# One step less between transposing the weights and using them in a shared-key attention stage

## The chip, the cores and the metric

The kernel runs on one core of one Trainium2 chip. The metric is the device time of one execution in microseconds; several runs are made and the median is given. Lower is better.

## The reference

The kernel is a decoder of two layers on x of shape (2, 512, 256) in float32. Layer 0 has a Mamba-like mixer, a cross attention with 16 heads and a mixture of eight experts. Layer 1 has the attention that this case is about, a hard cross attention and another mixture of experts. The attention of layer 1 has 8 query heads of width 128 and one key head and one value head shared by all of them, over 512 positions, without a mask and without a scale:

```
Q = einsum('bnd,hdk->bhnk', x, proj_q)      # x is layer-normalised; 2 batches, 8 heads, 512 x 128
K = einsum('bmd,dk->bmk', x, proj_k)
V = einsum('bmd,dv->bmv', x, proj_v)
logits = einsum('bhnk,bmk->bhnm', Q, K)
weights = softmax(logits, axis=-1)
O = einsum('bhnm,bmv->bhnv', weights, V)
Y = einsum('bhnv,hdv->bnd', O, proj_o)
```

## The kernel before, in words

The whole decoder is one program of six stages, one after the other. Each stage is written out as five instruction streams, one per engine, that wait for each other by semaphores; each engine works through its stream in order. The change is in the fourth stage, `shared_kv_stage`.

The factors of most products are kept as two parts, high and low, of type fp32r. A product of two such numbers is three matmuls (`products`, L2003): high by high, high by low, low by high. So ACT copies each result out of PSUM as the high part, and DVE subtracts it from the PSUM bank to get the low part.

After the keys and values are made, the stage runs a loop that is pipelined by hand. A unit n is one head of one batch, so there are `UN` = 16 units; a unit has `TB` = 4 query tiles of 128 rows, so there are `G` = 64 tiles, numbered g, with n, qt = divmod(g, 4). All engines run the same step counter g from 0 to `STEPS`. In step g:

- PE (L2085 to L2098) makes the scores of tile g (128 x 512, L2041), in steps with qt 0 and 1 half each of the next unit's queries (L2032), the four transposes of the normalised weights of tile g - `LAG`, with `LAG` = 3 (L2050), then one of the four output parts of an earlier unit (L2059) and one of the four projection parts of a unit before that (L2070). Which parts is told by `output_part(g)` and `projection_part(g)`.
- DVE (L1938 to L1948) makes the low part of a unit's output (`low_output`, L1912) in the step after its fourth output part; the row maximum of tile g and its negative (L1894, L1896); the inverse of the row sum of tile g-1 (L1903); the low part of the transposed tile g-4 (`low_transposes`, L1919); and at qt 2 the low part of the next queries (L1907). In one step it also adds the finished projection of batch 0 to X and takes its statistics (`take_output(0)`, L1922).
- ACT (L1984 to L1998) copies the high part of the transposed tile g-4 (L1980), makes the exponential with the row sum of tile g (L1992), at qt 1 copies the next queries (L1967), and at the end of the step with a unit's fourth output part copies the unit's output (`take_o`, L1973).
- POOL (L1857) multiplies the exponentials of tile g by the inverse sum (L1861).

The output of unit v (`output`, L2059) accumulates in PSUM bank 5 over the four key tiles m. Each part needs the transposed weights of all four query tiles of the unit, which is why its first part waits for `pt_ready` to reach 4(v+1), that is for the unit's last `low_transposes`; and for `o_ready` to reach v, so that bank 5 has been read. The first projection part of a unit waits for `o_ready` to reach v+1.

The transposed weights lie in two buffers by unit (PT[n % 2]), as do the queries and the outputs. Scores lie in banks 0 and 1, transposes in 2 and 3, queries in 4, projections in 6 and 7.

Of the kernel before, what the change touches and what calls it, by code (L numbers as in the profile page):

```python
# [19 lines left out]
TB = S // P  # L20
# [1748 lines left out]
def shared_kv_stage(nc, ctx, sh, A):  # L1769
# [3 lines left out]
    H, DK = 8, 128  # L1773
    UN = B * H
    G = UN * TB
    LAG = 3
    STEPS = G + 2 * TB + LAG + 2

    def output_part(g):

        v, m = divmod(g - LAG - 1, TB)
        return v - 1, m

    def projection_part(g):

        v, i = divmod(g - LAG - 2, TB)
        return v - 2, i

    PS, X, XN, XT = sh.PS, sh.X, sh.XN, sh.XT
# [56 lines left out]
    with stage, nc.Block() as block:  # L1846
# [21 lines left out]
        def _(dve):  # L1868
# [21 lines left out]
            def maximum(g):  # L1890
                dve.wait_ge(s_mm, g + 1)
                if g >= NPB:
                    dve.wait_ge(p_ready, g - NPB + 1)
                dve.tensor_reduce(mx[:, g % NPB:g % NPB + 1], PS[:, g % 2, :], AX.X, ALU.max).then_inc(mx_ready, 1)  # L1894
                dve.wait_ge(mx_ready, g + 1)
                dve.tensor_scalar(nmx[:, g % NPB:g % NPB + 1], mx[:, g % NPB:g % NPB + 1], -1.0, None,  # L1896
                                  ALU.mult).then_inc(nmx_ready, 1)

            def inverse_sum(g):
                dve.wait_ge(p_ready, g + 1)  # L1900
                if g >= NPB:
                    dve.wait_ge(pn_ready, g - NPB + 1)
                dve.reciprocal(rs[:, g % NPB:g % NPB + 1], sm[:, g % NPB:g % NPB + 1]).then_inc(rs_ready, 1)  # L1903

            def low_queries(n):
                dve.wait_ge(qh_ready, n + 1)
                dve.tensor_tensor(QT[n % 2][1][:, :], PS[:, 4, :], QT[n % 2][0][:, :].bitcast(F32),  # L1907
                                  ALU.subtract).then_inc(q_ready, 1)

            def low_output(n):  # L1910
                dve.wait_ge(oh_ready, n + 1)
                dve.tensor_tensor(OT[n % 2][1][:, :], PS[:, 5, :], OT[n % 2][0][:, :].bitcast(F32),  # L1912
                                  ALU.subtract).then_inc(o_ready, 1)

            def low_transposes(g):
                n, qt = divmod(g, TB)
                cols = slice(qt * P, (qt + 1) * P)
                dve.wait_ge(pth_ready, g + 1)
                dve.tensor_tensor(PT[n % 2][1][:, :, cols], PS[:, 2 + g % 2, :].rearrange("p (m q) -> p m q", m=TB),  # L1919
                                  PT[n % 2][0][:, :, cols].bitcast(F32), ALU.subtract).then_inc(pt_ready, 1)  # L1920

            def take_output(b):  # L1922
                dve.wait_ge(sh.x_back, 16)
                for bank in range(2):
                    dve.wait_ge(y_mm, (b + 1) * H)
                    i = b * TB + 2 * bank
                    dve.tensor_tensor(X[:, i:i + 2, :], X[:, i:i + 2, :],
                                      PS[:, 6 + bank, :].rearrange("p (i d) -> p i d", i=2),
                                      ALU.add).then_inc(y_taken, 1)
                for i in range(b * TB, (b + 1) * TB):  # L1930
                    following.tile(dve, i, y_taken, 2 * b + 2)

            low_queries(0)
            for g in range(STEPS):
                n, qt = divmod(g, TB)
                v, m = output_part(g - 1)
                if 0 <= v < UN and m == TB - 1:
                    low_output(v)  # L1938
                if g < G:
                    maximum(g)  # L1940
                if 1 <= g <= G:
                    inverse_sum(g - 1)
                if 0 <= g - LAG - 1 < G:
                    low_transposes(g - LAG - 1)
                if qt == 2 and n + 1 < UN:
                    low_queries(n + 1)
                if projection_part(g) == (H - 1, TB - 1):
                    take_output(0)  # L1948
            queries.vector(dve, following.rstd_ready, xT_done)
            take_output(1)  # L1950
# [2 lines left out]
        def _(act):  # L1953
# [9 lines left out]
            def take_q(n):  # L1963
                act.wait_ge(q_mm, n + 1)
                if n >= 2:
                    act.wait_ge(s_mm, (n - 1) * TB)
                act.activation(QT[n % 2][0][:, :], PS[:, 4, :], ACT.Copy).then_inc(qh_ready, 1)  # L1967
# [15 lines left out]
            take_q(0)  # L1983
            for g in range(STEPS):  # L1984
                n, qt = divmod(g, TB)
                if 0 <= g - LAG - 1 < G:
                    take_transposes(g - LAG - 1)
                if g < G:
                    act.wait_ge(nmx_ready, g + 1)
                    if g >= NPB:  # L1990
                        act.wait_ge(pn_ready, g - NPB + 1)
                    act.activation(Pr[g % NPB][:, :], PS[:, g % 2, :], ACT.Exp, bias=nmx[:, g % NPB:g % NPB + 1],  # L1992
                                   accum_out=sm[:, g % NPB:g % NPB + 1]).then_inc(p_ready, 1)
                if qt == 1 and n + 1 < UN:
                    take_q(n + 1)
                v, m = output_part(g)
                if 0 <= v < UN and m == TB - 1:
                    take_o(v)  # L1998
# [3 lines left out]
        def _(pe):  # L2002
# [29 lines left out]
            def query_part(n, k):  # L2032
                b, h = divmod(n, H)
                if n >= 1 and k == 0:
                    pe.wait_ge(q_ready, n)
                last = products(PS[:, 4, :], [w[:, h, k, :] for w in wqs], [x[:, k, b * S:(b + 1) * S] for x in XTs],
                                k == 0, k == KD - 1)
                if k == KD - 1:
                    last.then_inc(q_mm, 1)
# [43 lines left out]
            for k in range(KD):  # L2083
                query_part(0, k)
            for g in range(STEPS):  # L2085
                n, qt = divmod(g, TB)
                if g < G:
                    scores(g)
                if qt < KD and n + 1 < UN:
                    query_part(n + 1, qt)  # L2090
                if LAG <= g < G + LAG:
                    transposes(g - LAG)
                v, m = output_part(g)
                if 0 <= v < UN:
                    output(v, m)
                v, i = projection_part(g)
                if 0 <= v < UN:
                    project(v, i)  # L2098
# [1291 lines left out]


STAGES = [mamba_stage, cross_stage, experts0_stage, shared_kv_stage, hard_cross_stage, experts1_stage]


# [75 lines left out]
```

## Time and profile before

| | |
|---|---|
| time, median of 3 runs | 995.02 us (992.95 to 997.7) |
| the profiled execution's own time | 992.95 us |
| its span | 991.2 us |
| PE busy | 891.3 us (90%) |
| DVE busy | 669.6 us (68%) |
| ACT busy | 503.0 us (51%) |
| POOL busy | 326.5 us (33%) |
| mean granted clock of PE | 0.956 |

The span is what the trace covers; the time is the span and what lies around it. Busy is the time in which an engine had an instruction in work; matmuls are pipelined and the ends of their records are modelled, so the distance between the starts of two matmuls says more than the length of one. An idle time of an engine costs something only if the engine is what the rest waits for.

### The profile page before, as it was taken

To read this page: it belongs to the slowest core of one execution; us is meant where nothing else is said; L and a number is where in the kernel's file an instruction comes from. 1 tells how busy PE (TensorE), PEld (TensorE's weight loads), DVE (VectorE), ACT (ScalarE), POOL (GpSimd) and SP (SyncE) were. 2 spreads that over 40 slices of the span, in tenths; PEclk is the share of its full clock that TensorE was granted. 3 is DMA by queue.
4 is the path that set the end of the run, shared out by engine and by line. 5 is a ranking of instruction groups with operands and counts; after the bars stand their busy time and mean duration, and the time that the engine had idled before them with its cause. 6 is when DMAs were issued, how large, how long until landed. Compare 5 with 4: busy or idle time off the path is not lost. (4 is left out here: it accounts for less than half of the span.)

```text
span 991.2 us, 13446 instructions
## 1 busy us (share of the span) xinstructions
PE 891.3 (90%) x4350; PEld 492.0 (50%) x4354; DVE 669.6 (68%) x1367; ACT 503.0 (51%) x997; POOL 326.5 (33%) x329
## 2 busy tenths in 40 slices
PE   5888888999999987799969999998988999869996
PEld 2445554333323334366756888787432232534575
DVE  5865668888899933455456777775689987445654
ACT  3886454677777772012125665553216878342321
POOL 7326536200000001156416666563330000125823
PEclk9999999999999998699879999999998999959999
DMA  5040027022222902833320000000200550075200
GB/s 156 1 159 0 1 50 113 8 51 50 50 50 64 325 1 71 321 138 120 111 68 1 1 1 1 1 1 1 79 3 12 198 198 1 1 262 195 69 18 27
DMA packets 41657, 73.83 MB, mean 74 GB/s; under 512 B 8964, under 2 KB 27780, under 8 KB 40436
## 3 DMA queue, kind: packets, MB, share of 16 engines
q1 hardware_dynamic: 36372, 59.68, 19.6%
q0 software_dynamic: 4400, 13.11, 4.3%
q8 instruction: 37, 0.61, 0.3%
q14 instruction: 32, 0.26, 0.1%
q10 hardware_dynamic: 816, 0.17, 0.1%
HBM read 49.67 MB, written 10.49 MB: 61 GB/s over the span
## 5 line engine op out<-in xcount | busy, mean ns | idle before, releaser
L1081 DVE TENSOR_REDUCE c_amx<-PS 128x1 f32<-128x512 f32 x256 | 158.9, 683 | 26.6 <-PE PS L981 26.4
L1174 ACT ACTIVATE c_aE<-PS 128x512 f32<-128x512 f32 x256 | 132.6, 603 | 47.1 <-PE PS L993 46.9
L1861 POOL TENSOR_SCALAR s_Pn<-s_Pr,s_rs 128x512 f32<-128x512 f32 x64 | 100.1, 1568 | 75.4 <-DVE s_rs L1903 75.2
L72 POOL TENSOR_SCALAR rstd<-mv 128x4 f32<-128x4 f32 x8 | 1.9, 232 | 336.6 <-DVE mv L95 336.5
L981 PE MATMUL PS<-c_aKs,c_aQs 99*128 99x512 bf16 x256 | 96.0, 384 | 5.2 <-DMA c_aQs<-area 3.6
L993 PE MATMUL PS<-c_aQs,c_aKs 99*128 99x512 bf16 x256 | 94.5, 380 | 3.5 <-ACT c_aE L1174 2.3
L1081 DVE TENSOR_REDUCE h_amx<-PS 128x1 f32<-128x512 f32 x128 | 79.5, 683 | 8.6 <-PE PS L981 8.3
L1174 ACT ACTIVATE h_aE<-PS 128x512 f32<-128x512 f32 x128 | 67.5, 601 | 21.6 <-PE PS L993 21.3
L1992 ACT ACTIVATE s_Pr<-PS,s_nmx 128x512 f32<-128x512 f32 x64 | 44.1, 690 | 63.0 <-DVE s_nmx L1896 62.9
L1004 PE MATMUL PS<-c_aE,c_VB 128*17 128x512 f32 x512 | 67.4, 598 | 0.1
L981 PEld LDWEIGHTS PS<-c_aKs,c_aQs 99*128 99x128 bf16 x256 | 24.8, 97 | 79.0 <-DVE c_amx L1081 55.7
L1894 DVE TENSOR_REDUCE s_mx<-PS 128x1 f32<-128x512 f32 x64 | 44.1, 688 | 29.4 <-PE PS L2005 28.9
L3263 PE MATMUL PS<-area,g_XsT 128*128 x120 | 56.2, 612 | 0.8 <-ACT g_XsT L3200 0.8
L981 PE MATMUL PS<-h_aKs,h_aQs 99*128 99x512 bf16 x128 | 49.6, 395 | 7.7 <-DVE h_amx L1081 7.0
L993 PE MATMUL PS<-h_aQs,h_aKs 99*128 99x512 bf16 x128 | 48.4, 390 | 2.1 <-ACT h_aE L1174 1.2
L1919 DVE TENSOR_TENSOR s_PTl<-PS,s_PTh 128x512 fp32r<-128x512 f32 x64 | 43.0, 674 | 2.4 <-ACT s_PTh L1980 2.4
L3205 ACT ACTIVATE g_H<-g_H 128x1024 f32<-128x1024 f32 x15 | 15.9, 1057 | 52.9 <-DVE g_H L3139 52.9
L993 PEld LDWEIGHTS PS<-c_aQs,c_aKs 99*128 99x128 bf16 x256 | 24.6, 98 | 32.2 <-ACT c_aE L1174 9.6
L2055 PE MATMUL PS<-ident,s_Pn 128*128 128x128 f32 x256 | 38.5, 273 | 2.0 <-DVE s_PTl L1919 2.0
L1980 ACT ACTIVATE s_PTh<-PS 128x512 fp32r<-128x512 f32 x64 | 37.9, 594 | 2.6 <-PE PS L2055 2.6
L2055 PEld LDWEIGHTS PS<-ident,s_Pn 128*128 128x128 f32 x256 | 31.2, 140 | 11.8 <-issue 2.6
L2807 ACT ACTIVATE e_XsT<-PS 128x256 f32<-128x256 f32 x15 | 5.8, 383 | 59.2 <-PE PS L2854 59.2
(495 smaller groups left out, 1982.7 us busy)
## 6 DMA issues: line engine op xcount, KB each, us to landing
area<-in_e_w SPq DMA_DIRECT2D x16, 512.0 KB, 9.7
area<-in_g_w SPq DMA_DIRECT2D x8, 1024.0 KB, 6.4
c_aKs<-area SPq DMA_DIRECT2D x48, 128.0 KB
g_B<-in_g_b SPq DMA_DIRECT2D x1, 4096.0 KB, 14.1
c_aQs<-area SPq DMA_DIRECT2D x48, 64.0 KB
h_aQs<-h_QP SPq DMA_DIRECT2D x48, 64.0 KB
early<-in_ctxT SPq DMA_DIRECT2D x2, 1024.0 KB, 7.3
e_B<-in_e_b SPq DMA_DIRECT2D x1, 2048.0 KB
```

Source lines behind the costliest of these rows:

```text
L981: pe.matmul(PS[:, n % MB, :], self.Qs[u % self.NQ][:, j, qt * P:(qt + 1) * P], self.Ks[self.key_buffer(u)][:, j % self.KH, half * BANK:(ha ...
L993: pe.matmul(PS[:, MB + n % XB, :], self.Ks[self.key_buffer(u)][:, j % self.KH, kt * P:(kt + 1) * P], self.Qs[u % self.NQ][:, j, :], start= ...
L1004: last = pe.matmul(PS[32 * j:32 * j + VW, 6, :], self.V[:, self.value_unit(u), kt, j % self.KH, :], self.E[kt % 2][:, j, :], start=(kt == ...
L1081: dve.tensor_reduce(self.mx[:, qt, j, half:half + 1], PS[:, n % MB, :], AX.X, ALU.max).then_inc(self.max_done, 1)
L1174: act.activation(self.E[kt % 2][:, j, :], PS[:, MB + x % XB, :], ACT.Exp, scale=0.25).then_inc(self.exp_done, 1)
L1861: pool.tensor_scalar(Pn[g % NPB][:, :], Pr[g % NPB][:, :], rs[:, g % NPB:g % NPB + 1], None, ALU.mult).then_inc(pn_ready, 1)
L1894: dve.tensor_reduce(mx[:, g % NPB:g % NPB + 1], PS[:, g % 2, :], AX.X, ALU.max).then_inc(mx_ready, 1)
L1919: dve.tensor_tensor(PT[n % 2][1][:, :, cols], PS[:, 2 + g % 2, :].rearrange("p (m q) -> p m q", m=TB), PT[n % 2][0][:, :, cols].bitcast(F3 ...
L1980: act.activation(PT[n % 2][0][:, :, qt * P:(qt + 1) * P], PS[:, 2 + g % 2, :].rearrange("p (m q) -> p m q", m=TB), ACT.Copy).then_inc(pth_ ...
L1992: act.activation(Pr[g % NPB][:, :], PS[:, g % 2, :], ACT.Exp, bias=nmx[:, g % NPB:g % NPB + 1], accum_out=sm[:, g % NPB:g % NPB + 1]).then ...
L2055: last = pe.transpose(PS[:, 2 + g % 2, m * P:(m + 1) * P], Pn[g % NPB][:, m * P:(m + 1) * P], sh.ident[:, :])
L3263: last = pe.matmul(PS[:, 1 + p % 2 * NB1 + half, :], XsT[p % 2][:, k, :], W1[:, k, bass.ds(e * F + half * BANK, BANK)], start=(k == 0), st ...
```

## The change

The output parts and the projection parts of every unit move one step ahead of where they were, on all engines, and the loop has one step less. The condition for `take_output(0)` is written out; with the new `projection_part` it is met in the step one before the old one, and it is the same test.

```
@@ -1774,16 +1774,16 @@
     UN = B * H
     G = UN * TB
     LAG = 3
-    STEPS = G + 2 * TB + LAG + 2
+    STEPS = G + 2 * TB + LAG + 1
 
     def output_part(g):
 
-        v, m = divmod(g - LAG - 1, TB)
+        v, m = divmod(g - LAG, TB)
         return v - 1, m
 
     def projection_part(g):
 
-        v, i = divmod(g - LAG - 2, TB)
+        v, i = divmod(g - LAG - 1, TB)
         return v - 2, i
 
@@ -1944,7 +1944,7 @@
                     low_transposes(g - LAG - 1)
                 if qt == 2 and n + 1 < UN:
                     low_queries(n + 1)
-                if projection_part(g) == (H - 1, TB - 1):
+                if (g - LAG - 1) % TB == TB - 1 and (g - LAG - 1) // TB - 2 == H - 1:
                     take_output(0)
```

So output (v, m) stood in step 4v + 8 + m and stands in step 4v + 7 + m; projection (v, i) stood in step 4v + 13 + i and stands in step 4v + 12 + i. No wait is written anew or taken away.

## Rows read from the trace of the kernel before

**Rows 1.** The page's clock row: 40 slices of 24.8 us, in tenths.
```profile
PEclk9999999999999998699879999999998999959999
```

**Rows 2.** By stretch: length, busy PE, PEld, DVE, ACT, POOL (x instructions), clock, DMA share, GB/s.
```profile
590.00:620.00 30.00, 30.00 (x173) 25.53 (x172) 21.43 (x54) 18.13 (x42) 18.41 (x12) 1.00 0.01 1
```

**Rows 3.** Timeline of steps 30 to 32: start, length, engine, line, operation, [idle before].
```profile
593.16 0.40 PE L2005 MATMUL PS<-s_PTh,s_Vl 128*128 128x512 f32 x1
...
593.37 0.69 ACT L1992 ACTIVATE s_Pr<-PS,s_nmx 128x512 f32<-128x512 f32 x1 [1.13 <-DVE s_nmx L1896]
...
593.75 0.39 PE L2005 MATMUL PS<-s_KTh,s_QT1h 128*128 128x512 f32 x1
...
593.93 0.68 DVE L1907 TENSOR_TENSOR s_QT0l<-PS,s_QT0h 128x512 fp32r<-128x512 f32 x1
...
594.64 0.69 DVE L1894 TENSOR_REDUCE s_mx<-PS 128x1 f32<-128x512 f32 x1
...
594.80 0.48 PE L2005 MATMUL PS<-s_PTh,s_Vh 128*128 128x512 f32 x1
...
595.53 0.67 DVE L1919 TENSOR_TENSOR s_PTl<-PS,s_PTh 128x512 fp32r<-128x512 f32 x1
595.56 0.69 ACT L1992 ACTIVATE s_Pr<-PS,s_nmx 128x512 f32<-128x512 f32 x1 [0.92 <-DVE s_nmx L1896]
...
595.93 0.39 PE L2005 MATMUL PS<-s_KTh,s_QT0h 128*128 128x512 f32 x1
...
596.24 0.59 ACT L1973 ACTIVATE s_OT1h<-PS 128x512 fp32r<-128x512 f32 x1
...
596.86 0.69 DVE L1912 TENSOR_TENSOR s_OT1l<-PS,s_OT1h 128x512 fp32r<-128x512 f32 x1 [0.65 <-ACT s_OT1h L1973]
...
597.46 0.68 DVE L1894 TENSOR_REDUCE s_mx<-PS 128x1 f32<-128x512 f32 x1
...
598.34 0.67 DVE L1919 TENSOR_TENSOR s_PTl<-PS,s_PTh 128x512 fp32r<-128x512 f32 x1
```

**Rows 4.** Timeline of step 46, behind the statistics of batch 0.
```profile
633.48 0.67 DVE L1919 TENSOR_TENSOR s_PTl<-PS,s_PTh 128x512 fp32r<-128x512 f32 x1
...
634.29 0.63 PE L2055 MATMUL PS<-ident,s_Pn 128*128 128x128 f32 x4 [1.27 <-DVE s_PTl L1919]
```

**Rows 5.** Timeline of step 7, at the start of the loop.
```profile
535.45 0.63 PE L2055 MATMUL PS<-ident,s_Pn 128*128 128x128 f32 x4 [0.53 <-DVE s_PTl L1919]
...
536.69 0.67 DVE L1919 TENSOR_TENSOR s_PTl<-PS,s_PTh 128x512 fp32r<-128x512 f32 x1
```

**Rows 6.** Timeline from the scores of tile 63 to the end of the loop.
```profile
675.74 0.39 PE L2005 MATMUL PS<-s_KTh,s_QT1h 128*128 128x512 f32 x1
...
680.82 0.60 PE L2055 MATMUL PS<-ident,s_Pn 128*128 128x128 f32 x4
...
682.32 0.60 PE L2055 MATMUL PS<-ident,s_Pn 128*128 128x128 f32 x4
...
684.28 0.39 PE L2005 MATMUL PS<-s_PTh,s_Vl 128*128 128x512 f32 x1
...
684.71 0.60 ACT L1973 ACTIVATE s_OT0h<-PS 128x512 fp32r<-128x512 f32 x1 [1.16 <-PE PS L2005]
...
686.18 0.47 PE L2005 MATMUL PS<-s_PTh,s_Vh 128*128 128x512 f32 x1 [1.15 <-DVE s_OT0l L1912]
```

**Rows 7.** Waits of PE in the timeline, and the stretches behind them (columns of rows 2).
```profile
35.81 3.70 PE L750 MATMUL PS<-XT,early 128*128 128x512 f32 x8 [1.60 <-ACT early L626]
...
391.95 1.97 PE L113 MATMUL PS<-ident,X 128*128 128x128 f32 x8 [2.92 <-DVE X L62]
...
392.00:393.00 1.00, 1.00 (x5) 1.00 (x6) 0.10 (x1) 0.00 (x0) 0.00 (x0) 0.50 1.02 364
...
519.11 0.80 PE L2005 MATMUL PS<-s_XTh,s_wqh 128*128 128x512 f32 x1 [0.93 <-DVE s_Vl L1888]
...
519.00:522.00 3.00, 2.89 (x6) 1.83 (x6) 0.06 (x1) 0.00 (x0) 0.00 (x0) 0.51 0.00 0
```

More of the change, by code:

```diff
@@ L1776, in shared_kv_stage @@
     LAG = 3
-    STEPS = G + 2 * TB + LAG + 2
+    STEPS = G + 2 * TB + LAG + 1
     def output_part(g):
-        v, m = divmod(g - LAG - 1, TB)
+        v, m = divmod(g - LAG, TB)
         return v - 1, m
     def projection_part(g):
-        v, i = divmod(g - LAG - 2, TB)
+        v, i = divmod(g - LAG - 1, TB)
         return v - 2, i
@@ L1946, in _ @@
                     low_queries(n + 1)
-                if projection_part(g) == (H - 1, TB - 1):
+                if (g - LAG - 1) % TB == TB - 1 and (g - LAG - 1) // TB - 2 == H - 1:
                     take_output(0)
```

## The prediction

> **What bounds the kernel now.** I read the page first for TensorE's clock, then the busy time by stretch, then the timeline of the changed stage. The stage runs from about 505 to 697 us. The page's clock row [rows 1] has 9 (90% or more) in each slice between 530 and 700 us. In the stretch from 590 to 620 us [rows 2] PE is busy for 30.00 of 30.00 us at clock 1.00, DVE for 21.43, ACT for 18.13 and POOL for 18.41. So the steps of the main loop follow each other at PE's pace, and the other three have room in time. The room does not matter, though, if PE, which works in order, is made to wait for them at one point. The timeline of steps 30 to 32 [rows 3] shows where that can be. The reader is to see three things in it.
>
> First, PE's positions. Step 31 (qt = 3) starts its scores at 593.75; its output matmuls start at 594.80, so scores and transposes together take 1.05 us. Second, DVE's answer to the same step: its maximum starts at 594.64, once the scores are there, and the low part of the transposes (L1919) at 595.53, 0.89 later. Third, the hand-over of a finished unit, which stands in step 32 now: exponential on ACT at 595.56, high part of the output (L1973) at 596.24, 0.68 later; low part on DVE (L1912) at 596.86, another 0.62; and only then, at 597.46, another 0.60, this step's maximum, with the low transposes at 598.34, 0.88 after that.
>
> **The change, part by part.** A unit v is one head of one batch, four query tiles, in steps 4v to 4v+3. Its transposes stand in steps 4v+3 to 4v+6 on PE, and the low part of the last of them is made by DVE in step 4v+7. The output matmuls stood in steps 4v+8 to 4v+11 and now stand in 4v+7 to 4v+10. Nothing is added or removed: the same matmuls, the same copies, no DMA, no other buffer. What moves is, on PE, 16 units' outputs (12 matmuls each) and projections (12 each), on ACT 16 L1973 copies, on DVE 16 L1912 subtractions and one take_output(0) with its statistics, each by one step. The third edit only writes the old test out in new terms: step 43 by either form, which is still the step of the last projection of batch 0. SP's queue has nothing in this loop, and POOL's stays in its order; its Pn work keeps its step.
>
> *The new wait.* Output (v,0) needs all four low transposes of v. The last is made by DVE in the step that PE is in at that very moment, behind that step's maximum, which needs that step's scores. Before the change there were a step's end and the next step's scores and query products between the two. Now there is only one transposes group. Behind the waiting matmul stand the projection and the next step's scores, and for these wait DVE, ACT and POOL, all of them. So the wait is on the path in full.
>
> *Its size without anything else.* From rows 3: low transposes start at 595.53. What PE needs from the start of such a subtraction to its own next instruction is 0.81 us: in the one place where this is seen, the subtraction starts at 633.48 and PE goes on at 634.29 [rows 4]. So PE would go on at 596.34, instead of 594.80: 1.54 us. This is the lower price of a unit.
>
> *Its size with the hand-over.* The low output of v-1 now comes first in DVE's step 4v+7, ahead of the maximum. It follows ACT's copy, which stands behind the exponential of step 4v+6. In rows 3 the exponential of step 30 starts at 593.37, and the output it would take ends at 593.16 + 0.40 = 593.56, in time. So the copy at 593.37 + 0.68 = 594.05, the low output at 594.67 (DVE is by then done with the low queries, 593.93 + 0.68 = 594.61), the maximum at 594.67 + 0.60 = 595.27, the low transposes at 596.15, PE at 596.96. Against 594.80 that is 2.16 us. I take this value, since each interval in it is read from rows and the order on each engine is fixed. It holds for v = 1 to 14: 14 x 2.16 = 30.2.
>
> *The first unit* has no hand-over. The start of the loop [rows 5] has transposes of step 7 at 535.45 (so PE would be free for the output 0.35 later, the distance from transposes at 594.45 to output at 594.80 in the same timeline as rows 3) and the low transposes of tile 3 at 536.69: PE goes on at 537.50, and the wait is 1.7.
>
> *Beside it.* take_output(0) now stands a step earlier. It blocks DVE for about 3 us, and this costs PE a wait of 1.27 now [rows 4]. That wait may go or stay, 0 to -1.27; PE arrives later, but DVE begins the block later too, so I take half, -0.6.
>
> *The end.* Unit 15 starts its output in the drain, where no scores are left. Now, from scores 63 at 675.74 to the first output matmul of unit 15 at 686.18 it is 10.44 us [rows 6]; there it waits 1.15 us for the low output of unit 14, so the copy chain sets it. With the change: scores 63 to output (14,0) 3.21 (596.96 - 593.75), its output and projection 1.13 (594.80 to 595.93, the next step's scores), two drain steps of 1.50 each (680.82 to 682.32), transposes to output 0.35, to its third matmul 0.46 (684.28 less 682.32 and 1.50), to the copy 0.43 (684.28 to 684.71), to PE 1.47 (684.71 to 686.18): 10.05. Behind it both have the same matmuls left. That is -0.4. In exchange, scores 63 has had one output and projection more ahead of it, 1.13, and only the waits of v = 0 to 13.
>
> *The sum:* 1.7 + 13 x 2.16 + 1.13 - 0.4 - 0.6 = 29.9 us. Against the profiled execution (span 991.2, time 992.95) this is 1022.9. The median of the three runs is 995.02, 2.07 higher, so I put the time at 1025. Without the hand-over 14 waits are 1.54 instead of 2.16 and the sum is 21.2; with nothing given back in the middle and at the end it is 30.9.
>
> *The clock.* The sum holds only if PE keeps its 2.4 GHz level over a wait of 2.16 us in every unit. In this trace the clock row stays at 9 in the slice with a wait of 1.60 us (at 35.81), and the clock is 0.50 behind one of 2.92 us (at 391.95); and it was 0.51 behind a wait of only 0.93 us (at 519.11), which followed on a run of short matmuls [rows 1, 7]. 2.16 lies between 1.60 and 2.92, at 0.43 of the way, and what goes ahead of it here is dense work of 512 and 256 columns, as around the waits of 1.27 and 1.15 us of rows 4 and 6, where the clock row stayed at 9. The price of a fall: from 519 to 522 us PE was busy for 2.89 us at 0.51, the 1.2 GHz level; at 2.4 GHz half of it would do, so a fall costs about 1.4 us. I leave it out of the sum and keep it as a rival.
>
> The Trainium skill speaks against leaving it out. "TensorE: Matmul & The Clock Gate", section "HAM oscillation — how this bites in real kernels", describes a kernel whose matmul bursts are each followed by a wait and whose clock falls again at every one of them, so that the cost is paid per tile and not once. By that rule all 15 waits would carry the fall, and the time would be about 1046 by the price read above; by the two dense waits of rows 4 and 6 it would be 1025. Those are shorter than the new one, so the trace leaves it open.
>
> **The rivals.**
> *B, the clock falls at some or all of the waits.* For it: the 2.92 us wait, and that the new wait is longer than any over which this trace shows the clock kept. Against it: the density of the work in between. Falls at 0.43 of 15 waits, 6.5 x 1.4 = 9, give 1034; falls at all 15 give 21, 1046; if a fall lasted longer than at 519, more, up to some 1050.
> *C, the hand-over does not delay the maximum.* It needs ACT's copy some 0.6 us earlier than its place behind the exponential. For it: ACT is busy for only 60% of the time. Against it: ACT takes its work in order, and the 0.68 and 0.62 of rows 3 are spent in dependence. 21.2 instead of 29.9: 1016.
> *D, not slower.* The mechanism is slack of PE: if its busy spans, whose ends are modelled, hid at least 2.2 us per unit in which the array stood still behind something else, the new wait would take the place of that, and the earlier end of the pipeline (-0.4), the shorter block (-0.6) would be left: 994. It decides from the point where PE reaches the output of a qt = 3 step 3.2 us after that step's scores, rather than 1.05. Against it: 30.00 of 30.00 in rows 2, and the work between scores and output in rows 3 leaves no such place.
> That the change does not do what it says is hardly a rival: the step functions are shared by all three engines, so they move together.
>
> **How the numbers follow.** A (the sum, clock kept) 0.58, with its own range 1019 to 1031, from the waits' reading error of 0.2 us each and the two givings-back; B 0.27; C 0.10; D 0.04; 0.01 for anything else. About 5 us (0.5%) is what a measurement of this kernel can tell from no change. From C's 1016, with a little room, to the end of B's stated cases, the range is 1013 to 1046; it leaves out D and what lies beyond B's 15 falls. Slower by more than 0.5%: A, B and C, 0.95; within 0.5%: D for the most part, 0.03; faster 0.02.
>
> **What would show it.** In the timeline after, each qt = 3 step has PE idle ahead of the first output matmul, with DVE's L1919 as releaser, 15 times, about 2.1 us each; DVE's order there is L1912, L1894, L1919; four steps take 12.25 us instead of 10.09 (from scores 31 at 593.75 to scores 63 at 675.74, less the wait of 1.27, over 8 [rows 3, 4, 6]); PE is busy for some 83% of such a stretch rather than all of it. In the drain the wait of 1.15 for the low output stays. Waits of 1.5 say that the hand-over was wrong (C); a clock below 1.00 between 545 and 700 us says B; no such idle says that the reading of PE as the bound was wrong.

## The result: 1040 us, and the profile after

The changed kernel takes 1040.35 us in the median of 4 runs (1037.04 to 1044.63), the kernel before 995.57 us beside it. The ratio is 1.0454, with a 95% interval of 1.0408 to 1.0500: 45 us slower. The profiled execution took 1041.43 us, span 1039.6. The time was inside the stated range and the direction was as forecast, but the case held likeliest (A, the clock kept, 1019 to 1031) is not the one that came: it was B, the fall of PE's clock, behind 13 of the 15 waits of the units 0 to 14.

All of it lies in the changed stage. From the first scores to the last projection the kernel before takes 168.26 us (523.45 to 691.71), the changed one 216.77 (523.63 to 740.40): 48.5 us more, and the spans differ by 48.4.

Waits in the stage after, 524 to 740 us; the columns are engine, buffer, line, what was waited for, us in total, times, longest:

```profile
POOL s_Pn L1861 <- DVE s_rs L1903: 122.0, 56, 22.4
ACT s_Pr L1992 <- DVE s_nmx L1896: 107.5, 61, 4.8
DVE s_mx L1894 <- PE PS L2005: 82.1, 46, 3.5
...
PE PS L2005 <- DVE s_PTl L1919: 28.9, 16, 2.1
```

The last row is the new one: PE waits for the low transposes, once per unit. The three above it are other engines, which wait longer because PE is late: in the kernel before, from 523 to 692 us, they come to 75.2, 62.9 and 28.9 us.

The timeline of one unit's turn after the change, start, length, engine, line, operation, and the idle time before it. It answers to [rows 3]; step 31 of [rows 3] is here a step of the same kind, and the line numbers are unchanged:

```profile
586.38 0.69 ACT L1992 ACTIVATE s_Pr<-PS,s_nmx 128x512 f32<-128x512 f32 x1 [1.13 <-DVE s_nmx L1896]
...
586.77 0.39 PE L2005 MATMUL PS<-s_KTh,s_QT1h 128*128 128x512 f32 x1
...
586.94 0.68 DVE L1907 TENSOR_TENSOR s_QT0l<-PS,s_QT0h 128x512 fp32r<-128x512 f32 x1
...
587.06 0.59 ACT L1973 ACTIVATE s_OT1h<-PS 128x512 fp32r<-128x512 f32 x1
...
587.46 0.60 PE L2055 MATMUL PS<-ident,s_Pn 128*128 128x128 f32 x4
...
587.68 0.69 DVE L1912 TENSOR_TENSOR s_OT1l<-PS,s_OT1h 128x512 fp32r<-128x512 f32 x1
588.29 0.68 DVE L1894 TENSOR_REDUCE s_mx<-PS 128x1 f32<-128x512 f32 x1
...
589.16 0.67 DVE L1919 TENSOR_TENSOR s_PTl<-PS,s_PTh 128x512 fp32r<-128x512 f32 x1
...
589.89 0.51 PE L2005 MATMUL PS<-s_PTh,s_Vh 128*128 128x512 f32 x1 [1.83 <-DVE s_PTl L1919]
...
591.29 0.63 PE L2005 MATMUL PS<-s_KTh,s_QT0h 128*128 128x512 f32 x1
591.72 0.63 PE L2005 MATMUL PS<-s_KTl,s_QT0h 128*128 128x512 f32 x1
```

The reader is to see the chain as it was worked out ahead, with each start behind the one before: exponential 586.38, copy 0.68 later, low output 0.62 later, maximum 0.61, low transposes 0.87, PE 0.73. From the scores at 586.77 to the output at 589.89 it is 3.12 us, where 3.21 was expected. (The idle of 1.83 in brackets is the same wait of 2.1, less the modelled end of the transposes. The lengths of waits below are such idle times where the text says "idle".) And then the last two rows, which are the other part of the loss: matmuls of 512 columns start 0.43 us apart. In the same timeline at 587.00 and 587.23 they are 0.23 apart.

Stretches of the changed kernel, with length, busy time of PE, PEld, DVE, ACT and POOL (instructions), PE's granted clock, DMA share, GB/s; they answer to [rows 2]:

```profile
575.00:610.00 35.00, 30.27 (x141) 24.85 (x142) 17.06 (x44) 14.93 (x34) 15.66 (x10) 0.85 0.00 1
...
659.00:671.00 12.00, 10.54 (x58) 8.50 (x58) 9.30 (x25) 5.26 (x13) 5.61 (x4) 1.00 0.01 3
672.00:685.00 13.00, 11.92 (x58) 9.73 (x58) 6.60 (x17) 5.38 (x13) 5.65 (x4) 0.87 0.00 0
```

The clock was 1.00 right through this part of the kernel before [rows 1, 2]; it is 0.85 here. From one unit's output to the next it is 13.80 us in most cases (576.08, 589.89, 603.71 and so on), 3.7 more than the 10.09 of before: 2.16 of it is the wait, the other 1.55 the clock. Each fall starts 0.3 to 1.6 us behind the end of a wait, and all are as long as this one, behind the wait that ends at 576.08:

```profile
577.00:580.50 3.50, 3.50 (x13) 2.82 (x12) 1.52 (x4) 0.72 (x2) 0.67 (x2) 0.51 0.00 0
```

The last two rows of the table before it show that the clock does not fall at every wait. From 658.92 to 671.93 it was kept at 1.00, and that unit took 13.01 us with a second wait of 0.56 in it.

### The profile page after: what moved, and what is told of

Read it like the earlier page. It is cut to its first block and busy times, and to the rows that moved or that the text cites. A ratio compares the mean times of both kernels' runs of the same rounds, so it can differ in the third digit from the quotient of the medians.

```text
span 1039.6 us, 13450 instructions
## 1 busy us (share of the span) xinstructions
PE 915.1 (88%) x4354; PEld 506.9 (49%) x4354; DVE 669.2 (64%) x1367; ACT 503.6 (48%) x997; POOL 326.6 (31%) x329
## 5 line engine op out<-in xcount | busy, mean ns | idle before, releaser
L2005 PE MATMUL PS<-s_PTh,s_Vh 128*128 128x512 f32 x64 | 32.0, 499 | 28.9 <-DVE s_PTl L1919 28.9
L1919 DVE TENSOR_TENSOR s_PTl<-PS,s_PTh 128x512 fp32r<-128x512 f32 x64 | 43.1, 673 | 3.7 <-ACT s_PTh L1980 3.7
L2055 PE MATMUL PS<-ident,s_Pn 128*128 128x128 f32 x256 | 40.8, 284 | 1.1 <-DVE s_PTl L1919 1.1
L2055 PEld LDWEIGHTS PS<-ident,s_Pn 128*128 128x128 f32 x256 | 33.8, 149 | 11.9 <-issue 3.0
```

What stands on the lines that cost most here:

```text
L2055: last = pe.transpose(PS[:, 2 + g % 2, m * P:(m + 1) * P], Pn[g % NPB][:, m * P:(m + 1) * P], sh.ident[:, :])
```

## The experiments

One theory stood against its rivals. Theory 1: a unit loses 2.16 us by waiting, and 1.55 us more because PE's clock falls behind a wait of that length. Rivals: the loss comes from the new order itself, or from the projections, or the clock is a bystander.

### 1. Fill the wait with 8 spare matmuls

```
                     transposes(g - LAG)
+                if qt == TB - 1 and TB + LAG <= g < G:
+                    pe.wait_ge(q_ready, min(n + 2, UN))
+                    spare_matmuls(pe, sh, 4, 8)
                 v, m = output_part(g)
```

> The changed kernel, with 8 spare matmuls of 512 columns (their result is read by nobody) put on PE between the transposes and the output matmuls of each step with qt = 3, steps 7 to 63, where PE now stands still for 2.1 us. Theory 1 (each unit costs a wait of 2.16 us and, on top, 1.55 us because PE's clock falls to its lower level behind the wait): the 8 fill about 1.7 of the 2.16 us and delay nothing, the clock stays at 1.00 in the whole loop, four steps take 12.25 us, and the time falls from 1040 to about 1019 to 1025. Rival (the extra 1.55 us per unit comes from the new order of work itself, a port or a bank in dispute, and the clock is a bystander; or spare matmuls do not hold the clock): four steps stay at 13.80 us and the time at 1040.

Measured: 1023.9 us, ratio 1.0278 (1.0251 to 1.0306). The same stretch, and the rows around one fill:

```profile
575.00:610.00 35.00, 34.69 (x192) 27.56 (x192) 20.13 (x51) 17.43 (x42) 18.29 (x12) 1.00 0.00 1
...
585.49 1.89 PE L122 MATMUL PS<-identb 128*128 128x512 bf16 x8
587.49 0.50 PE L2005 MATMUL PS<-s_PTh,s_Vh 128*128 128x512 f32 x1
...
599.73 0.50 PE L2005 MATMUL PS<-s_PTh,s_Vh 128*128 128x512 f32 x1
```

The clock is 1.00 and a unit takes 12.24 us (587.49 to 599.73), where 12.25 was worked out. 16.5 us came back by adding work. From the first scores to the last projection this run takes 196.64 us, 28.4 more than before; that is the wait alone. The other 20.1 of the 48.5 is the clock, 1.55 for each of 13 falls. (By the medians and ratios it is 45 less 28, some 17 us: the profiled execution of the changed kernel lies 1 us above its median and that of the kernel before 2.6 below.) The rival that has the clock as a bystander falls, and so does the one that has spare matmuls unable to hold the clock.

### 2. Only the projections moved

```
-        v, i = divmod(g - LAG - 2, TB)
+        v, i = divmod(g - LAG - 1, TB)
```

`output_part` stays as before, and `STEPS` is one less.

> The kernel before, with the projection parts alone moved one step ahead (and one step less in the loop); the output parts stay where they were. Theory 1 puts the whole loss on the output parts: the low output that a projection needs is made in the step ahead of it as before, and PE meets no new wait, so 995, at most 1 us off to either side. Rival (half of the loss is the projections, which now follow their low output more closely): 1005 or more, with PE waits for L1912 in steps with qt = 0.

Measured: 997.18 against 996.73 us, ratio 1.0014 (0.9999 to 1.0030): no loss worth the name. Its trace has one new thing, in the middle, DVE's order with the statistics a step earlier and PE's answer:

```profile
629.66 1.28 DVE L1927 TENSOR_TENSOR X<-X,PS 128x512 f32<-128x512 f32 x2
630.98 1.41 DVE L91 BATCH_NORM_STATS2 st<-X 128x6 f32<-128x256 f32 x4
632.42 0.38 DVE L95 BATCH_NORM_AGGREGATE mv<-st 128x2 f32<-128x6 f32 x4
632.72 0.66 DVE L1912 TENSOR_TENSOR s_OT0l<-PS,s_OT0h 128x512 fp32r<-128x512 f32 x1
...
633.52 0.47 PE L2005 MATMUL PS<-s_PTh,s_Vh 128*128 128x512 f32 x1 [2.13 <-DVE s_OT0l L1912]
```

The block of three operations on DVE now stands ahead of a low output that PE needs, and PE waits 2.13 us, in place of the 1.27 of [rows 4]. Behind this wait, the longest of the loop in any of these traces, the clock stayed at 1.00; it comes once, not once per unit.

### 3. Only the outputs moved

```
-        v, m = divmod(g - LAG - 1, TB)
+        v, m = divmod(g - LAG, TB)
```

`projection_part` and `STEPS` stay as before.

> The kernel before, with the output parts alone moved one step ahead; the projection parts stay. Theory 1: the same wait of 2.1 us and the same fall of the clock in every unit, 1040, up to 2 us off. Rival (both parts of the change are needed for the loss): well under 1040, 1020 or less.

Measured: 1042.86 us, ratio 1.0470 (1.0440 to 1.0499). The whole loss is in this line. In its trace the clock falls 11 times in the loop: behind the first wait, of only 1.34 us of idle time (at 540.80), then not behind the next, of 2.09 (at 553.55), and behind 10 of the 12 waits of 1.82 to 1.84.

### 4. The old order with a wait put in

```
+                if qt == TB - 1 and TB + LAG <= g < G:
+                    pe.wait_ge(p_ready, g + 1)
                 v, m = output_part(g)
```

> The kernel before in its old order, with one wait more: in the 15 steps with qt = 3 from 7 to 63 PE waits, ahead of the output matmuls, for this step's exponential. By the rows of before that exponential ends 2.59 us after the scores start (593.75 to about 596.34), the output matmuls are due at 1.05, so the wait is about 1.6 us with the way back. Theory 1 in the form 'a wait of 1.6 us is enough for the clock': 15 x (1.6 + 1.5) = 47 us, 1040. Theory 1 in the form 'the clock keeps over 1.6 us, as it did at 35.81, and falls for 2.16': 15 x 1.6 = 24 us, 1019. Rival (the order of work costs, not the wait): under 1005.

Measured: 1020.32 us, ratio 1.0238 (1.0208 to 1.0269). 24 us for 15 waits of 1.6: the second form. A stretch and one of the waits:

```profile
575.00:610.00 35.00, 30.97 (x174) 25.77 (x173) 21.55 (x55) 18.37 (x42) 18.79 (x12) 1.00 0.00 1
...
584.46 0.49 PE L2005 MATMUL PS<-s_PTh,s_Vh 128*128 128x512 f32 x1 [1.34 <-ACT s_Pr L1992]
```

PE stood idle for 1.34 us in each unit and the clock was kept in this stretch. It fell once, from 539 to 542.5 us, behind the first of these waits, of 1.48 us (at 538.38).

### 5. The old order with a longer wait

```
+                if qt == 2 and TB + LAG < g < G and n + 1 < UN:
+                    pe.wait_ge(q_ready, n + 2)
                 v, m = output_part(g)
```

> The kernel before in its old order, with one wait more: in the steps with qt = 2 of units 2 to 14, PE waits ahead of the output matmuls for the low queries of that step. By the rows of before these start at 593.93, PE goes on 0.8 later at 594.75, and the output was due at 592.61: a wait of about 2.15 us, in 13 units. Theory 1: the length of the wait alone makes the clock fall (behind 1.83 us of idle time in the changed kernel it fell in every unit, behind 1.48 in the run with the projection first it was kept): 13 x (2.15 + 1.55) = 48 us, 1040 to 1045. Rival (the clock falls for the order of the changed kernel, the short wait-only run kept it because the order was the old one): 13 x 2.15 = 28 us, 1023.

Measured: 1039.85 us, ratio 1.0424 (1.0391 to 1.0457). This is the counterpart of the fourth: the order of work is that of before, and the clock falls by the length of the wait alone. Two units next to each other show both outcomes:

```profile
569.73 0.50 PE L2005 MATMUL PS<-s_PTh,s_Vh 128*128 128x512 f32 x1 [1.81 <-DVE s_QT1l L1907]
...
569.00:581.00 12.00, 10.42 (x58) 8.66 (x58) 7.05 (x19) 5.81 (x15) 6.04 (x5) 1.00 0.01 1
582.00:595.00 13.00, 11.96 (x58) 9.87 (x58) 6.56 (x17) 5.41 (x12) 5.46 (x5) 0.87 0.00 1
```

Behind equal idle times of 1.81 us the clock fell first (behind 544.76), was kept twice (behind 557.50 and 569.73), and fell from 581.96 on in every unit. What decides between the two at this length the runs do not show.

### 6. and 7. A smaller fill: 3 spare matmuls, and 1

The edit is that of the first experiment with 3 and with 1 in place of 8.

> The changed kernel with 3 spare matmuls of 512 columns in each wait instead of 8, which fill about 0.65 us of 2.16. PE's due work is no earlier, so if the clock is kept the time is that of 8 spare ones, 1024. Theory 1 in the form 'the length of PE's idle time decides, and 1.34 is short enough': 1024. Form 'nearly all of the wait must be filled': the clock falls in most units, 1035 to 1040.

> The changed kernel with 1 spare matmul of 512 columns in each wait. It leaves an idle time of about 1.6 us in the trace, between 1.48, behind which the clock was kept, and 1.83, behind which it fell. Kept: 1024, four steps in 12.25 us. Fallen: 1038 to 1040, 13.8 us. The straight reading (1.60 at 35.81 in the rows of before kept it) says 1024.

Measured: 1024.62 us (1.0295, 1.0272 to 1.0319) with 3, and 1022.87 us (1.0264, 1.0238 to 1.0291) with 1. One spare matmul does what eight do. With one, a wait and its stretch:

```profile
594.50 0.38 PE L122 MATMUL PS<-identb 128*128 128x512 bf16 x1
596.50 0.50 PE L2005 MATMUL PS<-s_PTh,s_Vh 128*128 128x512 f32 x1 [1.61 <-DVE s_PTl L1919]
...
575.00:610.00 35.00, 30.15 (x170) 24.76 (x169) 20.92 (x52) 18.10 (x42) 18.81 (x12) 1.00 0.00 1
```

It leaves 1.61 us of idle time in place of 1.83, and the clock is 1.00 in every stretch from 540 to 715 us, behind one early wait of 1.82 (at 547.85) too.

### 8. The projection ahead of the output in the waiting step

```
+                if qt == TB - 1:
+                    v, i = projection_part(g)
+                    if 0 <= v < UN:
+                        project(v, i)
                 v, m = output_part(g)
...
```

In the other steps the projection part stays behind the output part.

> The changed kernel, with the projection part put ahead of the output part on PE in the steps with qt = 3, so that 0.35 us of due work stands in the wait. Theory 1: the wait shrinks from 2.16 to 1.81 us (in the trace's idle from 1.83 to about 1.5), 5 us in all; if the clock is kept at that size, as behind the trace's 1.60 at 35.81, four steps take 11.9 us and the time is about 1019; if it falls as before, 1035. Rival (order does not matter, the wait moves along with the projection): 1040.

Measured: 1020.75 us, ratio 1.0250 (1.0219 to 1.0282). From 563 to 705 us all waits have 1.46 to 1.48 us of idle time and the clock is 1.00. It fell once, at the start of the loop, and not behind the longest wait:

```profile
538.76 0.49 PE L2005 MATMUL PS<-s_PTh,s_Vh 128*128 128x512 f32 x1 [1.34 <-DVE s_PTl L1919]
...
539.70:543.00 3.30, 3.30 (x12) 2.64 (x11) 1.52 (x4) 0.78 (x2) 0.98 (x2) 0.50 0.00 0
...
551.53 0.50 PE L2005 MATMUL PS<-s_PTh,s_Vh 128*128 128x512 f32 x1 [2.09 <-DVE s_PTl L1919]
...
551.00:563.00 12.00, 10.45 (x58) 8.70 (x58) 7.36 (x19) 6.13 (x15) 6.36 (x5) 1.00 0.01 2
```

The wait of 1.34 us lost the clock and the next, of 2.09 (at 551.53), kept it. So 0.35 us of due work in the wait gave back about 20 us, 5 by the wait and the rest by the clock.

### 9. Without the hand-over

```
             def low_output(n):
-                dve.wait_ge(oh_ready, n + 1)
-                dve.tensor_tensor(OT[n % 2][1][:, :], PS[:, 5, :], OT[n % 2][0][:, :].bitcast(F32),
-                                  ALU.subtract).then_inc(o_ready, 1)
+                pass
...
-                act.activation(OT[n % 2][0][:, :], PS[:, 5, :], ACT.Copy).then_inc(oh_ready, 1)
+                act.activation(OT[n % 2][0][:, :], PS[:, 5, :], ACT.Copy).then_inc(o_ready, 1)
...
-                                [o[:, i * P:(i + 1) * P] for o in OT[n % 2]], [w[:, h, :] for w in wos],
+                                [OT[n % 2][0][:, i * P:(i + 1) * P]] * 2, [w[:, h, :] for w in wos],
```

> The changed kernel without DVE's low part of the outputs (L1912): the projections use the high part in its place, with as many matmuls, and PE is released by ACT's copy. So it leaves out part of the computation, 16 subtractions of 0.69 us on DVE. Theory 1 splits the wait of 2.16 us into 1.54 (the low transposes of the same step) and 0.62 (the maximum delayed by the low output ahead of it). It expects waits of 1.5 us in each unit, 9 us less in all, and the clock kept, since it was kept behind 1.34 us (trace) in the run with the wait alone: four steps in 11.6 us, 1013 to 1017. If the clock falls all the same: 1031. Rival (the wait is for the hand-over itself, the bank that holds the output, and the low transposes are ready anyway): PE hardly waits, below 1005.

Measured: 1014.36 us, ratio 1.0193 (1.0169 to 1.0217), for a kernel that leaves out the low part of the outputs. One of its waits (its lines lie two lower than in the other kernels):

```profile
593.45 0.50 PE L2003 MATMUL PS<-s_PTh,s_Vh 128*128 128x512 f32 x1 [1.21 <-DVE s_PTl L1917]
```

1.21 in place of 1.83: the hand-over is worth 0.62 us, as read from [rows 3], and four steps take 11.64 us (581.81 to 593.45). The clock is kept. The wait that is left is for the low transposes, not for the output's bank.

### 10. and 11. A faster version of the kernel before

Statistics of batch 0 one tile per step, in steps 45 to 48:

```
                 if projection_part(g) == (H - 1, TB - 1):
-                    take_output(0)
+                    take_output(0, statistics=False)
+                elif projection_part(g)[0] == H:
+                    following.tile(dve, projection_part(g)[1], y_taken, 2)
```

> The kernel before with the statistics of batch 0 taken one tile per step in steps 45 to 48, and no spare matmuls. The run with both edits was at 0.9963 of before, about 3.7 us. By the trace the wait of 1.27 us is the whole of this part: 993.5 to 994.5. If the other part (the clock at the start of the stage) was the whole gain: 995.

Measured: 994.39 against 996.83 us, ratio 0.9978 (0.9960 to 0.9996). PE has no wait left between 628 and 650 us. The expected gain was 1.3 us; the measured one is 2.4, and its interval holds 1.3. With spare matmuls in two places besides:

```
             transposes_tensor(pe, PS, XN, sh.ident, None, 1, xT_done, sh.xn_back)
+            spare_matmuls(pe, sh, 7, 26)
...
+            spare_matmuls(pe, sh, 3, 3)
             pe.wait_ge(xkv_ready, KD * B + NKV)
```

> A try for a faster version, on the kernel before, in its old order: the statistics of batch 0 are taken one tile per step in steps 45 to 48 instead of all at the end of step 44, and 26 spare matmuls stand in PE's idle time of 6.75 us ahead of the keys, 3 more ahead of the first queries. The wait of 1.27 us behind the statistics should go (-1.3), the keys should start at the higher clock instead of 4.4 us at the lower (-2.1), and the queries at 519 too where the clock falls there (up to -1.4). Together 991 to 994, -3 to -5 us. Rival (DVE, not PE, sets when the keys are done, and the spare matmuls only add): no change or up to 2 us more.

Measured: 991.47 against 995.21 us, ratio 0.9963 (0.9949 to 0.9978), faster than both kernels, if by little. The stretch in which the keys are made, of the kernel before and then of this one:

```profile
507.00:512.00 5.00, 4.15 (x10) 3.31 (x11) 2.49 (x5) 0.60 (x1) 0.00 (x0) 0.50 0.00 0
```

```profile
507.00:512.00 5.00, 3.42 (x16) 2.47 (x15) 3.77 (x6) 0.60 (x1) 0.00 (x0) 1.00 0.01 3
...
504.63 2.97 PE L122 MATMUL PS<-identb 128*128 128x512 bf16 x13
509.18 0.47 PE L2007 MATMUL PS<-s_XTh,s_wkh 128*128 128x512 f32 x1 [1.58 <-DVE s_XTl L1883]
```

From the first keys to the first queries it is 9.20 us (509.18 to 518.38) where it was 11.26 (507.85 to 519.11), the 2.1 us expected. In the other traces with the old start this stretch takes 10.5 to 12.1 us, so the gain differs from one execution to the next. The intervals of this run and the last overlap, so the times do not show by themselves what the spare matmuls add. PE is not the only engine that counts here, though: a wait of 1.58 for DVE is left of the old 6.75.

## Why the prediction was right in direction and range, and wrong in its likeliest case

- *PE is the bound, and a wait of PE is paid in full.* Right. In the run in which the clock was kept (8 spare matmuls) four steps took 12.24 us, 10.09 and 2.16 together, and the stage 28.4 us more; the sum had said 29.9.
- *The size of the wait.* Right: 3.12 us from scores to output after the change, against 3.21, in the order on DVE that was given. The run without the low output shows the split into 1.54 and 0.62. C, that the hand-over delays nothing, fell with it.
- *The first unit.* The wait was 1.34 of idle time; the sum's 1.7 contains about 0.3 of a modelled end, as everywhere.
- *The block by the statistics.* Of the 1.27 us of [rows 4] a wait of 0.56 was left, 0.7 gained against 0.6 taken. That it has a worse place was seen only in the run with the projections alone.
- *The end.* A small miss. I let unit 15's output wait for the low output of unit 14. In the changed kernel, and in the fill run, it waits 1.66 us for L1919: on ACT and DVE the copies of the last transposes stand behind those of that output. From scores 63 it took 10.61 us in the fill run, not 10.05, so the drain gives 0.2 to the loss, not 0.4 back.
- *The clock: the step that failed.* The prediction put the fall at nothing in the sum, because 1.60 us had kept the clock in [rows 7] and the dense waits of 1.27 and 1.15 had kept it too, and gave B 0.27 against 0.58 for A. The wait came at 1.83 us of idle time, and behind it the clock fell in most units: 20.1 us by the traces, 17 by the medians. The price was well sized, 1.4 us per fall against 1.55. What was mis-sized is the share of the waits at which it falls, 6.5 of 15 by the prediction's own reading against 13 of 15. I had placed the wait at 0.43 of the way between 1.60 and 2.92 and read that as a chance of 0.43 per wait. Nothing in the rows supported a straight line between those ends, and the upper end was misread. The wait of 2.92 begins at 389.03, and the clock was down by 389.4, behind matmuls of 8 columns and four spare ones and hardly into the wait:

```profile
388.01 1.02 PE L122 MATMUL PS<-identb 128*128 128x512 bf16 x4
...
389.40:391.90 2.50, 0.00 (x0) 0.00 (x0) 1.38 (x4) 0.00 (x0) 0.25 (x2) 0.50 0.14 13
```

So that row said nothing of how long a wait the clock bears. The row at 519.11, a low clock behind a wait of 0.93, was evidence that short waits can do it, and it was put aside. That row does not settle it either: ten other traces have the same wait behind the same work, and in each the clock stayed at 1.00. That the time lies inside the range is owed to B alone, which was held to be half as likely as A; the sum itself said 1025.
- *The rule of the Trainium skill* weighed there, in "TensorE: Matmul & The Clock Gate", section "HAM oscillation — how this bites in real kernels", tells of matmul bursts that are each followed by a wait, with the clock lost again at each. This trace agrees in kind, with a clock of 0.85 over 35 us and a unit of 13.80 us, but not at every wait: 13 of 15 lost it, and those at 537.58 and 658.92 did not. The waits of the page's example are for DMA and about 3 to 5 us long; the prediction took its rule over to a wait of 2.16 us without weighing that. Here idle times of 1.83 us did it.

## What to carry to other kernels

Before moving work a step nearer to what it needs, read how long PE's own work covers the wait: here 1.05 us of cover stood against 3.1 us of chain, and all that there was to win was one drain step. A wait of the engine that sets the pace has two prices, its length and the clock behind it, and the second was 20.1 us here against 28.4 for the first. The second can be bought back cheaply: one spare matmul, or due work moved into the wait, brought back 17 to 20 of 45 us (the moved work about 5 of them by a shorter wait); and where PE is idle ahead of a dense part, spare matmuls can make that part start at the higher clock.

## What the runs showed of the hardware that was not expected

How near to each other kept and lost lie. With PE's idle time as the trace gives it, recurring once per unit of dense work, the clock was kept behind every wait of 1.18 to 1.21, of 1.46 to 1.48 and of 1.61 to 1.62 us in the steady part of the loop, and behind 1.34 there. It fell behind 32 of the 38 waits of 1.81 to 1.84 us in the four traces that have them. A spread of 0.2 us in the wait was worth 17 us in this stage: 1022.87 us with one spare matmul against 1040.35 without. The order of the work was not needed for it: a wait of 1.81 put into the old order gave 1039.85.

The length of one wait does not decide it alone. Single waits of 2.09 us (twice, at the start of the loop) and 2.13 kept the clock, and of the five first waits of 1.34 and 1.48 us three lost it. In the steady part the runs change the length of the wait and the idle share of a unit together, so they do not tell which of the two counts; and what makes one execution keep the clock and another lose it behind the same wait stays open.
